# Moving the last v and y products behind the scores of tile 1, and turning three incidence tiles wholly by DMA

### What is the reference?

```python
# stage 1
mask = adj > 0
head = mask / max(sqrt(sum(mask * mask, -1)), 1e-12)
inc = adj + head
x1 = layernorm(x + (inc @ x) / sum(inc, -1))
# stage 2
q, k, v = x1 @ Wq.T + bq, x1 @ Wk.T + bk, x1 @ Wv.T + bv
a = q @ k.T / sqrt(256) + adj + adj
out = layernorm(x1 + softmax(a) @ v)
```

### What was edited?

Two things change. For tiles 13, 14 and 15 of stage 1 the split and the DMA transposes cover all 2048 columns, and the TensorE transposes of the last 512 columns, with their two evictions, are left out. And v and y of tiles 14 and 15, which TensorE made inside and behind the scores of tile 0, are made between the scores of tile 1 and of tile 2. ScalarE copies them out behind the exponential and row_hi of tile 0, VectorE takes v_lo of both behind the evictions of tile 1, and y of tile 15 goes to the PSUM bank in which x1 was turned.

```diff
--- before.py
+++ after.py
@@ -49,6 +49,7 @@
     RING = 5
     TURNS = 3
     FIRST = 3
+    DENSE = NT - 3
     QK_SCALE = 1.0 / (2.0 * float(np.sqrt(D)))
     assert N % BANK == 0 and KD == 2 and NT % 2 == 0 and NT >= 12
     assert X_SCALE * Y_SCALE == QK_SCALE
@@ -217,11 +218,15 @@
 
         def y_bank(t):
 
-            return ps_o[0] if t >= NT - 2 else ps_s[NG - 1]
+            return {NT - 2: ps_o[0], NT - 1: ps_t[0]}.get(t, ps_s[NG - 1])
 
         def v_bank(t):
 
             return ps_o[1] if t == NT - 1 else (ps_t[1], ps_s[2])[t % 2]
+
+        def width(n):
+
+            return N if n >= DENSE else ROW
 
         def rows(n):
 
@@ -276,14 +281,14 @@
                 if m >= TURNS:
                     sp.wait_ge(prod_done, m - TURNS + 1)
                 sp.wait_ge(row_hi_done, rows(m))
-                sp.dma_start_transpose(t_hi[m % TURNS][:, 0:LAST * LANES, :],
-                                       row_hi[m % 2][:, 0:ROW]).then_inc(turned_hi[m % 2], 16)
+                sp.dma_start_transpose(t_hi[m % TURNS][:, 0:width(m) // P, :],
+                                       row_hi[m % 2][:, 0:width(m)]).then_inc(turned_hi[m % 2], 16)
 
             def turn_inc_lo(m):
 
                 sp.wait_ge(row_lo_done, rows(m))
-                sp.dma_start_transpose(t_lo[m % TURNS][:, 0:LAST * LANES, :],
-                                       row_lo[m % 2][:, 0:ROW]).then_inc(turned_lo[m % 2], 16)
+                sp.dma_start_transpose(t_lo[m % TURNS][:, 0:width(m) // P, :],
+                                       row_lo[m % 2][:, 0:width(m)]).then_inc(turned_lo[m % 2], 16)
 
             def turn_prob(t):
 
@@ -503,7 +508,7 @@
                     pe.wait_ge(wv_lo_done, 1)
                     pe.wait_ge(w_bias_done, 2 + KD)
                 else:
-                    pe.wait_ge(y_kept, t * KD)
+                    pe.wait_ge(y_kept, min(t, NT - 2) * KD)
                     if t >= 2:
                         pe.wait_ge(v_lo_done, t - 1)
                 if t >= NT - 2:
@@ -535,7 +540,7 @@
                     pe.wait_ge(x_lo_done[g], 1)
                 if m < FIRST:
                     pe.wait_ge(first_lo_done, m * NG + g + 1)
-                elif g == LAST:
+                elif g == LAST and m < DENSE:
                     pe.wait_ge(last_lo_done, rows(m))
                 product_group(m % 2, m % TURNS, g, x_split)
 
@@ -552,7 +557,7 @@
             last_transposes(3)
             for s in range(4, NT + 2):
                 inc_product(s - 2, 0)
-                if s < NT:
+                if s < DENSE:
                     last_transposes(s)
                 inc_product(s - 2, 1)
                 x1_transpose(s - 4)
@@ -593,16 +598,17 @@
             qk_chunk(0, 0, 0, first=True)
             qk_chunk(0, 0, 1, first=True)
             x1_transpose(NT - 1)
-            v_y_product(NT - 2)
             pe.wait_ge(v_lo_done, NT - 2)
             qk_chunk(0, 0, 2, first=True)
             pe.wait_ge(y_kept, (NT - 2) * KD)
             pe.wait_ge(xt_lo_done, NT)
             qk_chunk(0, 0, 3, first=True)
+            for c in range(NG):
+                qk_chunk(1, 1, c)
+            v_y_product(NT - 2)
             v_y_product(NT - 1)
-            for t in range(1, 3):
-                for c in range(NG):
-                    qk_chunk(t, t % 2, c)
+            for c in range(NG):
+                qk_chunk(2, 0, c)
             pe.wait_ge(v_lo_done, NT)
             pe.wait_ge(y_kept, NT * KD)
             prob_product(0, 0)
@@ -638,7 +644,7 @@
                 act.wait_ge(inc_done, m + 1)
                 if m - 2 >= FIRST:
                     act.wait_ge(turned_hi[b], turned_count(m - 2, b))
-                nc.scalar.copy(row_hi[b][:, 0:ROW], adj_s[:, m % RING, 0:ROW]).then_inc(row_hi_done, 1)
+                nc.scalar.copy(row_hi[b][:, 0:width(m)], adj_s[:, m % RING, 0:width(m)]).then_inc(row_hi_done, 1)
 
             def last_hi_group(m):
 
@@ -754,10 +760,10 @@
             xt_hi_tile(NT - 2)
             v_y_tile(NT - 3)
             xt_hi_tile(NT - 1)
+            layer2_step(0, 0)
             v_y_tile(NT - 2)
             v_y_tile(NT - 1)
             act.wait_ge(y_kept, NT * KD)
-            layer2_step(0, 0)
             layer2_step(1, 1)
             layer2_step(2, 0)
             layer2_step(3, 1)
@@ -809,7 +815,8 @@
                 dve.wait_ge(row_hi_done, rows(m))
                 if m - 2 >= FIRST:
                     dve.wait_ge(turned_lo[b], turned_count(m - 2, b))
-                nc.vector.tensor_tensor(row_lo[b][:, 0:ROW], adj_s[:, m % RING, 0:ROW], row_hi[b][:, 0:ROW],
+                nc.vector.tensor_tensor(row_lo[b][:, 0:width(m)], adj_s[:, m % RING, 0:width(m)],
+                                        row_hi[b][:, 0:width(m)],
                                         ALU.subtract).then_inc(row_lo_done, 1)
 
             def last_lo_group(m):
@@ -1043,13 +1051,13 @@
             score_chunk(0, 0, 0)
             xt_lo_tile(NT - 1)
             score_chunk(0, 0, 1)
-            v_lo_tile(NT - 2)
             score_chunk(0, 0, 2)
             score_chunk(0, 0, 3)
             softmax_bias(0)
-            v_lo_tile(NT - 1)
             dve.wait_ge(x1_kept, NT)
             layer2_step(1, 1, z=False)
+            v_lo_tile(NT - 2)
+            v_lo_tile(NT - 1)
             layer2_step(2, 0, z=False)
             layer2_step(3, 1)
             with dve.Fori(4, NT - 3, 2) as t:
```

### Where does the old version spend its time?

How to read it: one execution, slowest core, us unless ns; L and a number is a source line. 1 busy time by engine, 2 the same in 40 slices (tenths; PEclk the granted TensorE clock), 3 DMA queues, 4 the chain that set the end, 5 groups by cost and what they waited for, 6 DMA issues and landing times.

```text
span 323.4 us, 6520 instructions
## 1 busy us (share of the span) xinstructions
PE 297.3 (92%) x2368; PEld 230.3 (71%) x2368; DVE 240.9 (74%) x522; ACT 180.0 (56%) x235; POOL 93.0 (29%) x94
## 2 busy tenths in 40 slices
PE   0597876999999999999999999999999999999993
PEld 0597764899999999986456676667766676667783
DVE  3899998989999998345557787865696667865662
ACT  1769989899999953133655333455324542354320
POOL 1472376667777774211000000110011101100010
PEclk9979998999999999999999999999999999999999
DMA  7996499999999958700499999999888898895790
GB/s 251 369 397 266 86 196 244 226 275 222 243 242 239 231 97 139 273 0 2 155 236 204 223 240 230 246 263 229 169 226 227 220 203 208 211 235 106 146 148 33
DMA packets 117974, 65.97 MB, mean 204 GB/s; under 512 B 108608, under 2 KB 113600, under 8 KB 114112
## 3 DMA queue, kind: packets, MB, share of 16 engines
q1 hardware_dynamic: 117952, 65.68, 84.7%
HBM read 36.57 MB, written 2.10 MB: 120 GB/s over the span
## 4 chain that ended last, share of the span: by engine, by line
issue 53%; PE 28%; POOL 3%; DVE 3%; POOLq 0%; ACT 0%; DVEq 0%
PE ps_o L459 20%; PE ps_s L522 3%; PE ps_t L515 2%; POOL rstd L374 1%; PE ps_s L468 1%; PE ps_s L515 1%; PE ps_t L495 1%; POOL wv_lo L415 1%; DVE adj_s L796 1%; POOLq L425 0%; DVE z L834 0%; DVE x_t L845 0%; DVE stats L837 0%; POOL xs L380 0%; DVE yt_lo L1009 0%
## 5 line engine op out<-in xcount | busy, mean ns | idle before, releaser
L374 POOL TENSOR_TENSOR rstd<-var_eps,minus_half 128x1 f32<-128x1 f32 x32 | 40.3, 1260 | 190.7 <-DVE var_eps L841 190.7
L459 PE MATMUL ps_o<-x_split,t_hi 128*128 128x256 f16 x512 | 86.4, 275 | 1.7 <-DVE x_split L878 1.7
L459 PE MATMUL ps_o<-v_split,t_hi 128*128 128x256 f16 x512 | 84.7, 273 | 0.5 <-DMA t_lo<-row_lo 0.5
L742 ACT ACTIVATE adj_s<-adj_s,exp_bias 128x2048 f32<-128x2048 f32 x15 | 30.1, 2004 | 80.2 <-DVE exp_bias L985 80.1
L459 PE MATMUL ps_o<-x_split,t_lo 128*128 128x256 f16 x256 | 70.1, 274 | 0.0
L459 PE MATMUL ps_o<-v_split,t_lo 128*128 128x256 f16 x256 | 69.8, 273 | 0.0
L459 PEld LDWEIGHTS ps_o<-v_split,t_hi 128*128 128x128 f16 x512 | 50.0, 98 | 9.7 <-issue 1.2
L459 PEld LDWEIGHTS ps_o<-x_split,t_hi 128*128 128x128 f16 x512 | 49.9, 99 | 7.6 <-DVE x_split L878 1.9
L573 PE MATMUL ps_s<-xt_hi,yt_hi 128*128 128x512 f16 x128 | 48.5, 379 | 1.4 <-DVE chunk_max L973 1.4
L573 PE MATMUL ps_s<-xt_lo,yt_hi 128*128 128x512 f16 x128 | 48.5, 379 | 0.0
L573 PE MATMUL ps_s<-xt_hi,yt_lo 128*128 128x512 f16 x128 | 48.5, 379 | 0.0
(11 more groups left out here) (116 smaller groups left out, 423.6 us busy)
## 6 DMA issues: line engine op xcount, KB each, us to landing
adj_s<-in_adj SPq DMA_DIRECT2D x30, 1024.0 KB, 6.0
adj_s<-in_adj SPq DMA_DIRECT2D x4, 512.0 KB, 5.5
xs<-in_x SPq DMA_DIRECT2D x4, 512.0 KB, 8.8
out<-out_t SPq DMA_DIRECT2D x16, 128.0 KB, 2.6
t_hi<-row_hi SPq DMA_TRANSPOSE x30, 4.3
t_lo<-row_lo SPq DMA_TRANSPOSE x30, 4.3
wq_s<-in_wq SPq DMA_DIRECT2D x1, 256.0 KB, 7.8
wk_s<-in_wk SPq DMA_DIRECT2D x1, 256.0 KB, 7.7
```

The source lines that it names most:

```text
L374: nc.gpsimd.tensor_tensor(rstd[:, :], var_eps[:, :], minus_half[:, :], ALU.pow).then_inc(rstd_done, 1)
L459: last = nc.tensor.matmul(ps_o[p][:, 0:D], left[:, j, :], right[:, j, c:c + D], start=(j == 0 and a == 0), stop=(j == NT - 1 and a == 2))
L742: nc.scalar.activation(prob[b], score, ACT.Exp, scale=2.0, bias=exp_bias[:, :], accum_out=den[:, :]).then_inc(exp_done, 1)
```

### How fast was the old version?

| what | value |
|---|---|
| time, three executions | 328.31 us median (326.12 to 530.93) |
| the profiled execution | 325.21 us, span 323.4 us, granted clock 0.989 |
| busy over the span | TensorE 297.3 us (92%), VectorE 240.9 (74%), ScalarE 180.0 (56%), GpSimd 93.0 (29%) |
| TensorE busy, 105 to 146.3 us (late stage 1) | 41.3 of 41.3 us |
| TensorE busy, 146.3 to 162 us (between the stages) | 14.78 of 15.7 us |
| TensorE busy, 162 to 180 us | 17.52 of 18 us |
| TensorE busy, 180 to 300 us (stage 2) | 120 of 120 us |
| VectorE busy, 105 to 120 us | 14.01 of 15 us |
| turning transfers, issue to landing | t_hi 4.3 us, t_lo 4.3 us (medians of 30) |

### What was predicted before the run?

TensorE was taken to bound the kernel where the change acts. Dropped transposes (1.32 us) and the closed gap (1.56 us) summed to 2.9 us less, perhaps 2.5 with some stall: 324.2 us, range 321.5 to 327.5.

### Faster or slower?

New time over old: 0.9938, so faster.

The changed kernel took 323.51 us (median of 22), the kernel before 325.29 us in the same comparison (median of 22): ratio 0.9938, 95% interval 0.9919 to 0.9958. By the ratio that is 2.0 us less, 1.4 to 2.6 us by the interval; the two medians are 1.8 us apart. The prediction had 324.2 us and 2.9 us less.

A forecast was written before the change was run, and what follows sets the result against it.

The forecast's parts named there:

- The idle stretch between the stages: TensorE before the scores of tile 2: idle 1.41 us in the trace, counted as 1.56 us lost; it should close.
- the exponential of tile 0 starts 1.9 us sooner: ScalarE, tile 0: no longer behind the y copies, the exponential starts about 1.9 us sooner, so tile 1 evictions come sooner.
- TensorE arrives later: Between the stages: with v and y between the scores of tiles 1 and 2, TensorE comes to tile 2's scores later.
- what the dropped transposes give: Stage 1, TensorE: three four-piece transpose sets of 0.44 us leave, worth 1.32 us, with at most 0.2 us of stall.
- t_lo of tile 0: Before the first attention product: issued near 158.4 us, it should land near 162.7, against 163.5 when TensorE is ready.
- The rival of the forecast: t_lo of tile 0 late and x1 of tiles 10 to 13 stalling TensorE: 2.9 us lost plus 1 us, about 329 us.

### Why was the prediction right, and where its sizes were off?

The forecast was 324.2 us, 2.9 us less than before; measured were 323.51 us and 2.0 us less (1.4 to 2.6). The direction and the range held, and so did the main cause; one of the two effects named for it did not happen. The amount was too large by about 0.9 us. The absolute time hides this by luck: the forecast started from about 327 us, after a median of 328.31 us in three executions, while the kernel before took 325.29 us in the long comparison, and the two errors partly cancel.

**The main cause of the gain is the move of v and y of tiles 14 and 15** on TensorE, from the scores of tile 0 to behind those of tile 1, and of their copies on ScalarE behind the exponential of tile 0. With that move alone the kernel took 0.9943 of the time before (0.9912 to 0.9974), and 0.9947 in a second comparison, against 0.9938 for the whole change. With the whole-width turning alone it took 1.0009 (0.9977 to 1.0040).

**The idle stretch between the stages closed, as forecast.** Before, TensorE stood idle for 1.41 us inside the scores of tile 2, ahead of their second chunk, as VectorE had not yet evicted the second chunk of tile 1. After, it has no wait there. The forecast counted 1.56 us; with the move alone the way from the first scores to the first attention product went from 20.10 to 18.42 us, so 1.68 us.

**Of the two effects that the forecast named for it, one did all of the work.** The first was that the exponential of tile 0 starts 1.9 us sooner. It did: 7.02 us behind the first scores and not 8.92. VectorE's eviction of the second chunk of tile 1, which stands behind it in the chain, came sooner by the same 1.90 us (13.45 and 15.35 us behind the first scores). The second was that TensorE arrives later. It did not: TensorE is ready for the second chunk of tile 2 14.54 us behind the first scores in both kernels, as the same work stands ahead of it in another order. The order counts because v and y of tile 14 used to stand ahead of the last two chunks of the scores of tile 0, and so of the exponential. With the copies of v and y late on ScalarE but TensorE's own order as before, the exponential started 8.36 us behind the first scores, 0.83 us of the wait stayed, and the way to the first attention product was 1.23 us longer than in the changed kernel (ratio 0.9973). So 0.56 of the 1.90 us come from ScalarE's order and 1.34 from TensorE's.

The Trainium skill, Perfetto Trace Analysis, "Optimization Strategy", says to find the gaps on the engine that one optimizes, see what each one waits for, and make that start sooner or finish faster. The trace agrees: the gap of 1.41 us went because what it waited for started 1.90 us sooner, mostly by an order of TensorE's own list.

**The first step that was mis-sized: what the dropped transposes give.** The forecast counted 3 x 0.44 = 1.32 us, and a stall of at most 0.2 us, since VectorE would bring x1 of tile 10 some 0.7 us earlier. Late stage 1 became 0.86 us shorter, and x1 came only 0.33 us earlier (start at 118.75 us, 119.08 before). So the stall was 0.46 us and not 0.2: two steps of TensorE that should take 13.58 us took 13.98, and the next lost 0.06. The forecast counted what VectorE loses and gains, but left ScalarE out. Its cast of tile 13 grew from 1.46 to 1.88 us and stands ahead of t_hi of tile 12, a tile that still goes over TensorE. VectorE waited 0.42 us for that t_hi, and everything behind it came later: of the 0.7 us, 0.28 are left, and its way from x1 of tile 8 to x1 of tile 10 became 0.29 us shorter (15.01 to 14.72). With t_hi of tile 12 placed ahead of the cast, VectorE's wait was gone and that way fell to 14.22 us. That gave TensorE only 0.1 us (40.15 against 40.25 us), in an execution in which it ran closer behind VectorE from the start. So it is shown that the cast delayed VectorE; that taking the delay away gives TensorE the whole 0.4 us was not seen. VectorE's step of 7.08 us without any wait (x1 of tile 9 to x1 of tile 10), against 6.79 us for TensorE without transposes, is the next limit.

**The second: t_lo of tile 0.** The forecast had it landed 0.8 us ahead of TensorE. It landed behind it and cost 0.34 us. The issue of t_hi ahead of it held the queue for 2.89 us (1.94 before), so t_lo, ready at 159.02, was issued at 159.72. With the move alone the issue took 1.93 us in both profiles and there was no wait. It took 2.76 to 2.89 us in the three kernels that have both the late copies on ScalarE and the whole-width tiles, and 1.89 and 1.92 us in the two with the whole-width tiles alone. What goes with it is a transfer of instructions (8 KB on queue q14): it starts 1.07 to 1.08 us into the long issue in those three, and 0.23 to 0.46 us ahead of the issue in the five others. No run moved it alone, so the cause stays open.

**What was not seen at all: the end of the program.** TensorE's wait for the last t_lo pieces was 0.28 to 0.54 us in three profiles of kernels without whole-width tiles, and 0.85 to 1.13 us in five with them. In the changed kernel it is 0.85 us, 0.32 more than the 0.53 before. In the five, a transfer of instructions (16 KB on queue q8) starts 1.94 to 2.73 us behind the issue of the t_lo waited for, which lands in 4.50 to 4.92 us; in the three, 0.55 to 1.28 us behind it, and it lands in 4.07 to 4.33 us. Whether the instruction transfer is the cause, and why it falls at another place, is not shown.

The account of the changed kernel is then: 0.86 us less in late stage 1, 1.34 us less between the stages (1.68 less the 0.34 on t_lo), 0.32 us more at the end, so 1.88 us less. Behind the last z this execution lost another 0.28 us (5.05 us to the end, 4.77 before), as its last store landed in 1.98 us and not 1.70, and 1.6 us are left, which is what the two profiled spans differ by (323.4 and 321.8 us); over all executions it was 2.0 us. The whole-width turning has a share of 0.86 - 0.34 - 0.32 = 0.2 us in it, which no ratio here tells from nothing. The whole-width turning alone, with t_hi of tile 12 ahead of the cast, gave 0.9979 (0.9952 to 1.0005), so its gain too is not clear of the noise.

**The rival of the forecast**, that t_lo of tile 0 and the x1 tiles would give back all of the gain with 1 us more (329 us), named the two right places. They gave back 0.34 and 0.46 us.

### What carries over to other kernels?

Before work is taken off the limiting engine, look at the next engine's step: here TensorE stood at 7.23 us a step (turnings of x1 at 98.04 and 105.27 us before the change), and VectorE, where nothing held it, at 7.15 us (x1 at 96.16 and 103.31 us, in the changed kernel with t_hi of tile 12 placed early). Of 1.32 us taken off TensorE 0.86 came through. When an instruction is made wider, look at what stands behind it on the same engine and serves another tile; a cast longer by 0.42 us delayed a neighbour that had nothing to do with the change. To close a gap on the limiting engine, follow what it waits for back to its start, and look at that engine's own list too: here the exponential that everything hung on stood behind 1.33 us of TensorE's work that nobody needed yet. Moving that work behind did not delay TensorE, as it is the same work in another order; what closed the gap is that its input came sooner.

### What did the runs show of the hardware?

A set of four float32 128 x 128 transposes costs TensorE 0.44 us in a dense stream (125.20 to 125.64 us before the change), 0.11 us each, the same pitch as a float16 matmul of 256 columns. The Trainium skill, VectorE: DVE Perf Modes, "The three transpose paths", has 390 ns for one bf16 128 x 128 transpose on TensorE. No run here has a bf16 one; for the float32 ones the page of the changed kernel has a mean duration of 324 ns (88 of them), and the pitch, which is what counts here, is a third of that.

The time that the sync engine needs to issue one transfer that turns a tile of 2048 columns was 1.89 to 2.89 us at the same place in eight profiles. The long ones, 2.76 us and more, are the three with an instruction transfer that starts 1.07 to 1.08 us into the issue.

Of the last four turning transfers, those with no instruction transfer between their issue and their landing took 3.14 to 3.36 us, and those with the whole of one between them 4.07 to 4.92 us. This and the long issues are seen in eight profiles; neither was tested by a run of its own.
